# Expert blocks: rows and activations transposed by VectorE through strided transfers instead of by TensorE

## What was changed

The row fetch is cut in four: piece a (64 of the 256 channels) goes to partitions 32a to 32a+31, four list rows to a partition. One VectorE transpose instruction, which works in squares of 32 by 32, then turns a block's rows in SBUF (`turn_rows`); the strides in its operands and a new order of the rows of `w1` and `w2` on the host (`quarters`) make up for the rest. The activations are stored to a buffer in DRAM, `act_d`, in pieces of 128 channels (512 bytes), and loaded again in the same manner, four rows to a partition (2 KB contiguous), by SyncE (`put_act`, `get_act`); VectorE turns them with one instruction (`turned`). Only the last block's activations are still turned by TensorE. The order of the programs of TensorE, VectorE and SyncE changes with it.

```diff
@@ -161,6 +162,8 @@
     dd_d = nc.dram_tensor("delta_rows", [NB, 2, DT, 4, GC, 4, L], F32).ap()
     slot_d = nc.dram_tensor("slots", [NLIST, ROW], F32).ap()
 
+    act_d = nc.dram_tensor("act_quarters", [2, 4, P, INTER // 4], F32).ap()
+
     with ExitStack() as ctx:
         top = [(nc.sbuf_base + 63) // 64 * 64]
 
@@ -275,7 +279,11 @@
         w1_raw = at("w1_raw", [P, NRAW, 2 * INTER], F32, epoch + 96 * KB)
         sg = at("sg", [P, 2, INTER], F32, epoch + 96 * KB)
         ab = at("ab", [P, 2, INTER], F32, epoch + 100 * KB)
-        xb = at("xb", [P, 4, D], F32, rT_offset)
+
+
+        abp = at("abp", [P, 2, 4, INTER // 4], F32, epoch + 104 * KB)
+        xbt = at("xbt", [P, 2, DT, P], F32, dps_offset)
+        xb = at("xb", [P, 4, 4, D // 4], F32, rT_offset)
         xbT = at("xbT", [P, 2, 2, DT, P], F32R, rT_offset + 4 * KB)
         aT = at("aT", [P, 2, INTER], F32, rT_offset + 8 * KB)
         ob = at("ob", [P, 2, D], F32, xe_offset)
@@ -598,14 +608,6 @@
             w1_flat = w1[:, :, :, :, :].rearrange("p e s k n -> p (e s k n)")
             w2_flat = w2[:, :, :, :].rearrange("p e k n -> p (e k n)")
 
-            def turn_rows(i):
-                pe.wait_ge(rows_in[i % 4], 16 * (i // 4 + 1))
-                if i >= 1:
-                    pe.wait_ge(xbT_ready, i)
-                for dt in range(DT):
-                    mm = nc.tensor.transpose(xt_p[:, dt * P:(dt + 1) * P], xb[:, i % 4, dt * P:(dt + 1) * P], ident)
-                mm.then_inc(xt_full, 1)
-
             def up(i):
                 expert = pe.value_load(info[0:1, 0, i:i + 1], min_val=0, max_val=E - 1)
                 base = pe.snap((E - 1) * (2 * DT * 2 * INTER) - expert * (2 * DT * 2 * INTER))
@@ -625,10 +627,9 @@
                                               start=(t == 0), stop=(t == len(terms) - 1))
                     mm.then_inc(done, 1)
 
-            def turn_act(i):
+            def turn_last():
+                i = NBLK - 1
                 pe.wait_ge(ab_ready, i + 1)
-                if i >= 1:
-                    pe.wait_ge(aT_ready, i)
                 for k in range(INTER // P):
                     mm = nc.tensor.transpose(at_p[:, k * P:(k + 1) * P], ab[:, i % 2, k * P:(k + 1) * P], ident)
                 mm.then_inc(at_full, 1)
@@ -647,22 +648,19 @@
             for m, name in AFTER:
                 if name == "quad":
                     sum_quad(m, NQ - 1)
-                elif (m, name) == (LAST, "down1.3"):
-                    turn_rows(0)
-                    post(m, name)
                 else:
                     post(m, name)
-            turn_rows(1)
             pe.wait_ge(w2_in, 48)
             up(0)
-            for i in range(NBLK):
-                if i + 2 < NBLK:
-                    turn_rows(i + 2)
-                if i + 1 < NBLK:
-                    up(i + 1)
-                if i >= 1:
+
+            for i in range(NBLK - 1):
+                up(i + 1)
+                if 1 <= i < NBLK - 2:
                     down(i - 1)
-                turn_act(i)
+                if i == NBLK - 3:
+                    down(i)
+            down(NBLK - 2)
+            turn_last()
             down(NBLK - 1)
 
 
@@ -820,11 +818,12 @@
 
 
             def rows(i):
-                se.wait_ge(xt_full, i + 1)
+                se.wait_ge(row_turned, i + 1)
                 if i >= 2:
                     se.wait_ge(up_full, i - 1)
-                act_(xbT[:, i % 2, 0, :, :].rearrange("p k t -> p (k t)"), xt_p[:, 0:D],
-                     ACT.Copy).then_inc(xb_hi_ready, 1)
+                else:
+                    filled(se, LAST, "u7")
+                act_(xbT[:, i % 2, 0, :, :], xbt[:, i % 2, :, :], ACT.Copy).then_inc(xb_hi_ready, 1)
 
             def silu(i):
                 se.wait_ge(gate_full, i + 1)
@@ -1105,39 +1104,61 @@
             post(LAST, "down0")
 
 
+            def turn_rows(i):
+
+                ve_.wait_ge(rows_in[i % 4], 64 * (i // 4 + 1))
+                nc.vector.transpose(xbt[:, i % 2, :, :].rearrange("p k (t c) -> p c k t", c=4),
+                                    xb[:, i % 4, :, :].rearrange("p c (k t) -> p c k t", t=QU)
+                                    ).then_inc(row_turned, 1)
+
             def rows_lo(i):
                 ve_.wait_ge(xb_hi_ready, i + 1)
-                at_ = xbT[:, i % 2, :, :, :].rearrange("p s k t -> p s (k t)")
-                tt(out=at_[:, 1, :], in0=xt_p[:, 0:D], in1=at_[:, 0, :].bitcast(F32),
+                tt(out=xbT[:, i % 2, 1, :, :], in0=xbt[:, i % 2, :, :], in1=xbT[:, i % 2, 0, :, :].bitcast(F32),
                    op=ALU.subtract).then_inc(xbT_ready, 1)
 
             def gated(i):
                 ve_.wait_ge(sg_ready, i + 1)
                 ve_.wait_ge(up_full, i + 1)
                 if i >= 2:
-                    ve_.wait_ge(at_full, i - 1)
+                    ve_.wait_ge(act_out[i % 2], 16 * (i // 2))
                 else:
                     ve_.wait_ge(lo_split, E + NRAW + 2)
+                if i == NBLK - 1:
+
+                    tt(out=ab[:, i % 2, :].rearrange("p (k a n) -> p a k n", k=4, a=4),
+                       in0=up_p[i % 2][:, :].rearrange("p (a k n) -> p a k n", a=4, k=4),
+                       in1=sg[:, i % 2, :].rearrange("p (a k n) -> p a k n", a=4, k=4),
+                       op=ALU.mult).then_inc(ab_ready, 1)
+                    return
                 tt(out=ab[:, i % 2, :], in0=up_p[i % 2][:, :], in1=sg[:, i % 2, :], op=ALU.mult).then_inc(ab_ready, 1)
 
             def turned(i):
-                ve_.wait_ge(at_full, i + 1)
                 if i >= 2:
                     ve_.wait_ge(out_full, i - 1)
-                nc.vector.tensor_copy(aT[:, i % 2, :], at_p[:, :]).then_inc(aT_ready, 1)
-
+                if i == NBLK - 1:
+                    ve_.wait_ge(at_full, 1)
+                    nc.vector.tensor_copy(aT[:, i % 2, :], at_p[:, :]).then_inc(aT_ready, 1)
+                    return
+                ve_.wait_ge(act_in[i % 2], 16 * (i // 2 + 1))
+                nc.vector.transpose(aT[:, i % 2, :].rearrange("p (k t c) -> p c k t", c=4, t=QU),
+                                    abp[:, i % 2, :, :].rearrange("p c (k t) -> p c k t", t=QU)
+                                    ).then_inc(aT_ready, 1)
+
+            turn_rows(0)
             rows_lo(0)
             post(LAST, "down1")
+            turn_rows(1)
             rows_lo(1)
             for j in range(12, DT * E):
                 split(j)
             gated(0)
             for i in range(NBLK):
                 if i + 2 < NBLK:
+                    turn_rows(i + 2)
                     rows_lo(i + 2)
+                turned(i)
                 if i + 1 < NBLK:
                     gated(i + 1)
-                turned(i)
 
             for b in range(NB):
                 ve_.wait_ge(fin_in[b], 16)
@@ -1395,12 +1416,33 @@
 
                 row = list_row(i)
                 if i >= 4:
-                    sp.wait_ge(xt_full, i - 3)
+                    sp.wait_ge(row_turned, i - 3)
                 if i >= 8:
                     sp.wait_ge(added, 16 * (i - 7))
                 alone(sp)
-                sp.dma_start(xb[:, i % 4, :], slot_d[ds(row, P), 0:D]).then_inc(rows_in[i % 4], 16)
+                for a in range(4):
+                    sp.dma_start(xb[QU * a:QU * a + QU, i % 4, :, :],
+                                 slot_d[ds(row, P), a * D // 4:(a + 1) * D // 4].rearrange("(t c) d -> t c d", c=4)
+                                 ).then_inc(rows_in[i % 4], 16)
                 sp.dma_start(lst[:, i % 8, :], slot_d[ds(row, P), D:ROW]).then_inc(list_in[i % 8], 16)
+
+            def put_act(i):
+                sp.wait_ge(ab_ready, i + 1)
+                if i >= 2:
+                    sp.wait_ge(act_in[i % 2], 16 * (i // 2))
+                alone(sp)
+                sp.dma_start(act_d[i % 2].rearrange("a t n -> t a n"),
+                             ab[:, i % 2, :].rearrange("t (a n) -> t a n", a=4)).then_inc(act_out[i % 2], 16)
+
+            def get_act(i):
+                sp.wait_ge(act_out[i % 2], 16 * (i // 2 + 1))
+                if i >= 2:
+                    sp.wait_ge(aT_ready, i - 1)
+                else:
+                    sp.wait_ge(lo_split, E + NRAW + 3)
+                alone(sp)
+                sp.dma_start(abp[:, i % 2, :, :].rearrange("p c n -> p (c n)"),
+                             act_d[i % 2].rearrange("a (t c) n -> (a t) (c n)", c=4)).then_inc(act_in[i % 2], 16)
 
             sp.wait_ge(info_ready, 1)
             sp.wait_ge(padded, 16 * (E + 1))
@@ -1410,8 +1452,11 @@
             for j in range(E + NRAW, 2 * E):
                 load_piece(j)
             store(LAST)
-            for i in range(4, NBLK):
-                fetch(i)
+            for i in range(NBLK - 1):
+                put_act(i)
+                if i + 4 < NBLK:
+                    fetch(i + 4)
+                get_act(i)
             sp.wait_ge(added, 16 * NBLK)
             for b in range(NB):
```

(17 more changed lines are left out.)

## The program it belongs to

```python
x = layernorm(x + scan_block(x))                  # [4, 512, 256], T = 2048 tokens
# the experts, H = 256, INTER = 512, E = 8, TOPK = 2
logits = x @ router_w
top_logits, top_indices = top_k(logits, 2)
scores = softmax(top_logits)
for e in range(8):                                # the rows of each expert
    g, u = split(rows[e] @ w1[e], 2)              # 256 -> 2 x 512
    act = silu(g) * u
    out[e] = act @ w2[e]                          # 512 -> 256
combined = sum over the token's two experts of score * out
shared = (silu(x @ w_gate) * (x @ w_up)) @ w_down
x = layernorm(x + combined + shared)
```

## Baseline

| what | value |
|---|---|
| time, median of 3 runs | 641.58 us (641.38 to 643.66) |
| the profiled execution: its own time, its span | 643.12 us, 641.3 us |
| TensorE busy, whole span | 505.5 us (79%) |
| VectorE / ScalarE / GpSimd busy | 406.6 / 240.8 / 295.7 us |
| 480 to 520 us, in the expert blocks: TensorE busy | 40.00 of 40.00 us |
| the same stretch: VectorE / ScalarE / GpSimd busy | 13.01 / 11.26 / 12.09 us |
| the same stretch: granted TensorE clock | 1.00 (full) |
| the same stretch: DMA share, rate | 0.34, 51 GB/s |

### Profiler output for the unedited kernel

One profiled execution on the slowest core, in us unless ns is written; L12 is line 12 of the kernel. 1 busy time (PEld: TensorE's weight loads), 2 busy tenths in 40 slices (PEclk: granted clock), 3 DMA queues, 4 the chain that ended last, 5 costly groups with the idle time before them and its releaser, 6 DMA issues.

```text
span 641.3 us, 8118 instructions
## 1 busy us (share of the span) xinstructions
PE 505.5 (79%) x2150; PEld 339.8 (53%) x2150; DVE 406.6 (63%) x567; ACT 240.8 (38%) x405; POOL 295.7 (46%) x260
## 2 busy tenths in 40 slices
PE   5787671574987938779577999899999999999910
PEld 1322120132534625456344778788888888888710
DVE  0677774899899898997989678823333333333204
ACT  3624642571346713344333343422232222322203
POOL 0463792964697555974449232013333222223324
PEclk9555556678899977978879999999999999999965
DMA  2597459999999998999963854623333333332245
GB/s 84 132 277 239 98 146 238 238 239 258 267 265 235 232 263 200 258 242 226 295 141 116 336 206 120 193 34 54 55 50 51 53 57 51 51 51 42 25 90 197
DMA packets 39915, 102.63 MB, mean 160 GB/s; under 512 B 10033, under 2 KB 26417, under 8 KB 31537
## 3 DMA queue, kind: packets, MB, share of 16 engines
q1 hardware_dynamic: 32720, 92.77, 55.2%
q0 software_dynamic: 7152, 9.34, 9.2%
HBM read 84.89 MB, written 18.52 MB: 161 GB/s over the span
## 4 chain that ended last, share of the span: by engine, by line
PE 37%; POOL 4%; DMA 3%; issue 3%; DVE 2%; ACT 1%; POOLq 0%; DVEq 0%; ACTq 0%
PE bank L623 16%; PE bank L643 10%; PE bank L536 4%; PE bank L547 3%; PE bank L633 2%; DMA acc_rows<-ob,lst 2%; POOL hc L1238 2%; PE bank L606 1%; POOL slots L1219 1%; POOL fin_rs L1171 1%; DMA fin<-acc_rows 1%; PE bank L484 0%; ACT w L804 0%; DVE wide_dx L882 0%; ACT xe L708 0%
## 5 line engine op out<-in xcount | busy, mean ns | idle before, releaser
L1238 POOL TENSOR_TENSOR hc<-h,cc 128x512 f32<-128x512 f32 x128 | 161.3, 1276 | 105.7 <-DVE h L899 71.2
L899 DVE TENSOR_TENSOR_SCAN h<-bank,wide_dx 128x512 f32<-128x512 f32 x128 | 151.9, 1212 | 20.3 <-ACT bank L771 16.9
L1259 POOL DMA_INDIRECT acc_rows<-ob,lst x39 | 60.9, 1560 | 168.8 <-ACT ob L844 159.0
L623 PE MATMUL bank<-w,xbT 128*128 x468 | 117.3, 400 | 1.5 <-DVE ab L1121 0.9
L623 PEld LDWEIGHTS bank<-w,xbT 128*128 128x128 f32 x468 | 85.1, 188 | 18.5 <-issue 2.0
L771 ACT ACTIVATE bank<-wide_delta,aneg 128x512 f32<-128x512 f32 x96 | 64.3, 690 | 47.2 <-DVE h L899 39.2
L882 DVE TENSOR_TENSOR wide_dx<-wide_dx,bank 128x2048 f32<-128x2048 f32 x31 | 70.4, 2272 | 13.1 <-DMA wide_dx<-delta_rows 12.8
L643 PE MATMUL bank<-w,aT 128*128 x312 | 73.8, 379 | 1.7 <-DVE aT L1127 1.7
L1121 DVE TENSOR_TENSOR ab<-bank,sg 128x512 f32<-128x512 f32 x39 | 27.0, 691 | 74.6 <-PE bank L623 71.4
L536 PE MATMUL bank<-xhi,wg_hi 128*128 128x512 f32 x128 | 48.9, 466 | 25.3 <-DVE act L981 19.9
L547 PE MATMUL bank<-wd,act 128*128 128x256 f32 x256 | 62.5, 399 | 8.0 <-DVE sums L1001 6.3
(11 more groups left out here) (149 smaller groups left out, 592.2 us busy)
## 6 DMA issues: line engine op xcount, KB each, us to landing
wide_dx<-delta_rows SPq DMA_DIRECT2D x31, 1024.0 KB, 12.7
wide_delta<-delta_rows SPq DMA_DIRECT2D x24, 1024.0 KB, 12.3
w<-in_w SPq DMA_DIRECT2D x6, 1024.0 KB, 8.0
xb<-slots SPq DMA_DIRECT2D x39, 128.0 KB, 2.1
w_raw<-in_w SPq DMA_DIRECT2D x8, 512.0 KB, 5.3
xT<-in_xT SPq DMA_DIRECT2D x4, 512.0 KB, 5.6
delta_rows<-lnt SPq DMA_DIRECT2D x32, 64.0 KB, 5.8
wg_raw<-in_wgu SPq DMA_DIRECT2D x1, 2048.0 KB, 12.0
```

The lines of the kernel that those rows point to most:

```text
L623: mm = nc.tensor.matmul(dst[i % 2][:, :], xbT[:, i % 2, x, k, :], w1_flat[:, ds(base + ((w * DT + k) * 2 + half) * INTER, INTER)], start=( ...
L899: nc.vector.tensor_tensor_scan(out=h[:, n % 4, :], data0=da[(NG * b + n) % 3][:, :], data1=wide[1][(NG * b + n) // 4 % RING][:, n % 4, :], ...
L1238: po.tensor_tensor(out=hc[:, n % 8, :], in0=h[:, n % 4, :], in1=cc[:, b % 2, :], op=ALU.mult).then_inc(hc_ready, 1)
L1259: po.indirect_dma_start(out=acc_d, in_=ob[:, i % 2, :], in_offset=None, compute_op=ALU.add, out_offset=bass.IndirectOffsetOnAxis(ap=lst[:, ...
```

## Forecast, written ahead of the run

The prediction took the loop through DRAM (gate, store, load, turn, gate) as the limit: 7.4 us per block against 5.14 us, 2.26 us more for 38 blocks, 86 us, giving 728 us, with a range of 690 to 768 us.

## Timing with the edit

The kernel now needs 27.4% more time.

The changed kernel takes 817.92 us (median of 4 runs, 815.85 to 820.58) against 641.48 us; the ratio is 1.2743, with a 95% interval of 1.27 to 1.2787. It is 176 us slower. The forecast had the direction, but its 728 us and its range up to 768 us were too low.

What follows compares the result with a forecast made beforehand.

Steps and rivals of the forecast that it cites:

- TensorE's gain: Expert blocks: turns taken off TensorE free 0.57 us per block, some 22 us over 38 blocks, if TensorE stays the limit.
- The size of the loop: Gate, store, load, turn, gate, once per block: 7.4 us against 5.14 us, 86 us more over 38 blocks.
- SyncE's part: Store, five fetches, then load issued by SyncE: six issues at 0.52 us, about 3.1 us, estimated 3.4 us.
- The load: Loading the 256 KB of activations back from DRAM: lands in 2.1 us or a little more, say 2.4 us.
- the 0.69 us of the copy: VectorE's turn of the activations in the loop: costs about what the copy did, 0.69 us.
- The product with its handovers: VectorE's gate product in the loop, 0.69 us, with the loop's handovers, some 0.2 us.
- The second danger: TensorE, busy for 4.57 of 7.4 us, could drop to half clock; a block's products would then take 9.1 us.
- The strongest way to the other side: Both transfers land so fast that the loop stays below TensorE's 4.57 us per block: about 620 us; faster: 0.04.

## Afterwards

### Why the prediction was right in kind and too small in size

**The main cause** is a loop through DRAM that the new order of VectorE's program closes. The turn of block i waits for that block's activations to come back from DRAM, and the gate product of block i+1, whose result is the next thing to be stored, stands behind that turn. So each block pays gate product, store, load and turn one after the other: 9.49 us in the block that I took apart, 9.54 us in the mean, against 5.02 us before. With these two instructions of VectorE exchanged and nothing else, the kernel took 674.12 us instead of 817.92 us: 144 of the 176 us lost came back.

**That TensorE's gain would not be seen** was right. The prediction put that gain at 22 us, named this loop and let it replace TensorE as the limit. TensorE fell from 40.00 to 24.68 us busy in 40 us, and the turns that it was relieved of bought nothing. With the rows alone turned by VectorE, and no round trip, the step was 4.91 us in the middle of the blocks against 5.14 us, and the kernel took 645.72 us.

**The size of the loop was the step that failed**: 7.4 us per block were predicted, and 9.49 us were measured. SyncE's part, from store to load, is most of it: 3.4 us predicted, 4.81 us measured. I had taken six issues at 0.52 us, the distance of two neighbouring issues before the change. But the issues of the quarter fetches stand 0.75 us apart, and 0.84 us pass between the end of the store's issue and the first fetch, in which SyncE looks up the list row; neither was in the sum. The load took 2.97 us to its turn instead of 2.4. It was 3.13 us in the mean of the blocks with fetches, 2.64 to 2.73 us in the last three blocks, which have none, and 2.82 us in the mean when the load was issued ahead of the fetches; so fetches under way fit as a part of the excess, but no run sets them apart as its cause. The turn held VectorE for 0.94 us before the product could start, where I had put the 0.69 us of the copy. The product with its handovers came to 0.77 us instead of 0.89. Over 38 blocks these 2.1 us are 80 us, nearly all of the 90 us by which the prediction fell short. The rest is the start and the end (5.4 us together, below) and the step before the change, for which the prediction took the 5.14 us of one block, while the mean of all 38 is 5.02 us (4.6 us).

**Nothing was put in for the start**: the first gate product is 7.9 us later, for the weights' last pieces are issued behind four longer fetches. The end was 2.5 us shorter.

**SyncE's place in the sum** was checked from both sides. With VectorE's changed order kept and the load issued ahead of the fetches the kernel took 736.2 us, and the distance of store and load fell from 4.81 to 2.38 us. With that and VectorE's old order together it took 734.99 us, 61 us more than with VectorE's old order alone (674.12 us), because SyncE then waits for the store's landing before it begins to fetch, and its own sequence sets the step (7.31 us). SyncE's altered order helps against the loop and hurts without it.

The Trainium skill, "DMA: Bandwidth & Descriptors", section "Issuing engines are not separate DMA queues", says that the time a sequencer needs to start a DMA is "usually small relative to the DMA itself". Issue by issue the trace agrees: 0.35 to 0.57 us, against 2.1 to 2.9 us until the transfer has landed. But the issues of a block follow one another: store, lookup, five fetches and load occupy SyncE for 5.2 us (607.43 to 612.59), longer than any of these transfers takes to land. The Trainium skill, "DMA: Bandwidth & Descriptors", section "Rules for kernel authors", advises one large transfer in place of many small ones, since below 64 KB one pays mostly overhead; the trace agrees, a 32 KB quarter landing in the same 2.1 us as the 128 KB fetch that it was cut from.

**The second danger**, that TensorE's clock falls once it pauses, was not what cost the time. The granted clock fell to 0.86 of full speed in 480 to 520 us, a mix of its two levels, where TensorE was busy for 24.68 of 40 us, and it was 1.00 again with VectorE's order exchanged. But TensorE was off the chain of waits meanwhile (480 to 560 us), and VectorE's gate product never stood idle for its inputs (0.0 us in 430 to 780 us), though a product of TensorE took 457 instead of 400 ns in the mean.

**The strongest way to the other side**, transfers so fast that TensorE stays the limit, would have needed a loop under 4.57 us. The two transfers alone are longer, store to load 2.37 us and load to turn 2.64 us even in the last blocks without fetches.

### What to carry to other kernels

When work is moved off the busiest engine by way of DRAM, write down the program order of every engine that the round trip touches and look for an instruction that the next round needs, standing behind a wait for this one. Here such a loop was paid in full per block, with TensorE busy for 62% and the DMA engines for 37% of the time, and the double buffers did not help against it. Price the issuing engine by the spacing of its issues in that pattern, lookups included, and count what it must issue between the two ends of the trip. An order that helps while the loop stands can hurt once it has been cut, so judge it anew.

### What the runs showed of the hardware that was not expected

A quarter of the row fetch (32 KB, 128 pieces of 256 bytes) held SyncE for 0.57 us; the whole fetch before (128 KB in 128 pieces) held it for 0.34 us, and the store of 256 KB in 512 pieces for 0.37 us. So neither bytes nor the number of pieces alone set the issue's length; what does was not tried.

VectorE's transposes took 606 ns for 256 elements to a partition and 1,083 ns for 512, or 1.86 ns for each further element. Its subtraction of 256 elements and its copy of 512, at 423 and 691 ns in the kernel before, stand 1.05 ns per element apart. The Trainium skill, "Vector Engine (DVE) Microarchitecture Reference", section 3.8, has the transposition pipelined at one element per cycle and lane; no run here shows the length of a cycle. These strided float32 transposes take 1.8 times as long per further element as those two instructions, and no run tells the strides from the turning.
